# Two 16-head attention layers: heads in pairs in 32-partition strips, totals by a matrix of ones, division after the outputs

### What is the reference?

```python
# layer 1: causal, no biases          x, z = layernorm(x): (8, 256, 128)
scores = einsum('bhqd,bhkd->bhqk', q, k) / sqrt(8) + triu_mask(-1e8)
attn = softmax(scores, -1)
out = einsum('bhqk,bhkd->bhqd', attn, v)          # 16 heads of 8
x = x + einsum('bsv,mv->bsm', out, w_o)
...
# layer 7: weights mean(|W|) * sign(W), biases, no mask
att = softmax(einsum('bhtd,bhsd->bhts', q, k) * 8 ** -0.5, -1)
y = einsum('bhts,bhsd->bhtd', att, v)
x = x + binlinear(y, Wp, bp)
```

### What does the change do?

Queries, keys and values keep their layout, but a head is now found by its strip: heads 4j to 4j+3 lie in partitions 32j to 32j+31. The masked queries are made by one GpSimd operation for each sequence (4 masks instead of 16). A step handles two heads, c and c of the neighbouring strip. Their scores are products over 32 partitions each, into two banks. One VectorE reduction takes both heads' maxima; the exponentials are no longer summed and the probabilities no longer divided. ScalarE copies one head's transposed probabilities, VectorE the other's. Every second step the outputs of four heads are made in the four 32-column strips of one bank, and the same four matrices of probabilities are multiplied with 32 columns of ones into the other half of the bank, so that each output has its total at the same place. VectorE takes the reciprocal of the totals and multiplies. The steps of all 8 sequences form one unrolled chain of 64 pairs; the next sequence's projections are made in steps 1 and 3 of the one before, into bank 7, and there is no copy of the tokens. The one-head layer keeps its program in functions of its own. Cut to its core:

```diff
-                    for t in range(2):
-                        kw = 128 * (t + 1) if m.causal else T
-                        last = pe.matmul(sv[:, t, 0:kw], f.qm[:, par, h, t * 128:t * 128 + 128], f.k[:, par, 0:kw],
-                                         start=not m.causal, stop=True, skip_group_check=m.causal)
+            for t in range(2):
+                kw = 128 * (t + 1) if m.causal else T
+                for i, j in enumerate(h.groups):
+                    r = slice(32 * j, 32 * j + 32)
+                    last = pe.matmul(bank(M, 2 * (n % 2) + i)[:, t * T:t * T + kw],
+                                     f.qm[r, h.b % 2, h.c, t * 128:t * 128 + 128], f.k[r, h.b % 2, 0:kw],
+                                     start=not m.causal, stop=True, skip_group_check=m.causal)
...
-                    for kt in range(2):
-                        q0 = 128 * kt if m.causal else 0
-                        last = pe.matmul(ob[c:c + wd, q0:T], val, f.pt[:, h % 2, kt * T:kt * T + T - q0],
-                                         start=(kt == 0), stop=(kt == 1))
+            for o in (0, T):
+                for kt in range(2):
+                    q0 = 128 * kt if m.causal else 0
+                    for j in range(4):
+                        val = f.v[:, h.b % 2, kt, 4 * j + h.c, :] if o == 0 else f.ones
+                        last = pe.matmul(bank(M, 6)[32 * j:32 * j + 32, o + q0:o + T], val,
+                                         f.pt[:, h.block % 2, j, kt * T:kt * T + T - q0],
+                                         start=(kt == 0), stop=(kt == 1))
...
-                        last = nc.scalar.activation(f.p[:, h % 3, t, 0:kw],
-                                                    bank(M, 2 + h % 2)[:, t * T:t * T + kw], ACT.Exp,
-                                                    bias=f.ntop[:, h, t:t + 1], accum_out=f.total[:, h, t:t + 1])
+                    last = nc.scalar.activation(f.p[:, n % 3, i, t, 0:kw],
+                                                bank(M, 2 * (n % 2) + i)[:, t * T:t * T + kw], ACT.Exp,
+                                                bias=f.ntop[:, n % 2, 2 * i + t:2 * i + t + 1])
...
+            nc.vector.tensor_reduce(f.ntop[:, n % 2].rearrange("p (b t) -> p b t", b=2), two, AX.X, ALU.max,
+                                    negate=True).then_inc(S.maxed, 1)
+            nc.vector.tensor_copy(f.pt[:, h.block % 2, h.groups[1], 0:wd],
+                                  bank(M, 5, wd)).then_inc(S.copied_second, 1)
...
-                nc.vector.reciprocal(f.inv[:, h, :], f.total[:, h, :]).then_inc(S.inverted, 1)
-                for t in range(2):
-                    p = f.p[:, h % 3, t, 0:kw]
-                    last = nc.vector.tensor_scalar(p, p, f.inv[:, h, t:t + 1], None, ALU.mult)
+            nc.vector.reciprocal(f.inv, bank(M, 6)[:, T:2 * T]).then_inc(S.inverted, 1)
+            dve.wait_ge(S.inverted, h.block + 1)
+            nc.vector.tensor_tensor(f.ot[:, h.c, :], bank(M, 6)[:, 0:T], f.inv, ALU.mult).then_inc(S.divided, 1)
```

More of the change, by code:

```diff
@@ L79, in head_scale_mask @@
 def head_scale_mask():
[L81 to L84, removed]
+    return np.where(np.arange(D)[:, None] // 8 % 4 == np.arange(4), np.float32(8.0 ** -0.5), np.float32(0))
 class Parts:
@@ L770, in sp_stack @@
         sp_stack_hidden(M, sp, 0)
[L773 to L786, removed]
+PAIRS = 8 * B
@@ new lines, in heads_buffers, with __init__ @@
+def heads_buffers(M):
+    return arena(M, dict(q=(T,), k=(2, T), qm=(2, 4, T), v=(2, 2, 16, 32), ones=(32,), p=(3, 2, 2, T),
+                         pt=(2, 4, 2 * T), ntop=(2, 4), inv=(T,), ot=(4, T), wraw=(4, D), sgn=(D,), neg=(D,), wsum=(4,),
+                         wpad=(4, D), wt=(3, D), wo=(4, D)))
+class Pair:
+    def __init__(self, n):
+        self.n, self.b, self.x = n, n // 8, n % 8
+        self.c, self.block = self.x // 2, n // 2
+        self.groups = (0, 1) if n % 2 == 0 else (2, 3)
@@ new lines, in pe_binarised, with pe_heads, project_qk, project_v @@
+def pe_binarised(M, pe, m):
+    S, f = m.s, heads_buffers(M)
+    for i in range(3):
+        pe.wait_ge(S.binarised, i + 1)
+        pe.transpose(bank(M, 4)[:, i * D:i * D + D], f.wraw[:, i, :], M.ident[:]).then_inc(S.w_turned, 1)
+    pe.wait_ge(S.binarised, 4)
+    for i in range(4):
+        last = pe.transpose(bank(M, 5)[:, i * D:i * D + D], f.wpad[:, i, :], M.ident[:])
+    last.then_inc(S.w_turned, 1)
+    pe.wait_ge(S.w_ready, 2)
+def pe_heads(M, pe, m):
+    S, w, f = m.s, m.w, heads_buffers(M)
+    def project_qk(b):
+        if b >= 1:
+            pe.wait_ge(S.v, b)
+        if b >= 3:
+            pe.wait_ge(S.residual, b - 2)
+        for i, wt in ((0, w.q), (1, w.k)):
+            last = pe.matmul(bank(M, 7)[:, i * T:i * T + T], wt, M.z[:, b * T:b * T + T], start=True, stop=True)
+        last.then_inc(S.projected, 1)
+    def project_v(b):
+        pe.wait_ge(S.k, b + 1)
+        for t in range(2):
+            o = bank(M, 7)[:, t * D:t * D + D]
+            z = M.z[:, b * T + t * D:b * T + t * D + D]
+            last = pe.matmul(o, z, w.v, start=True, stop=not m.binary)
+            if m.binary:
+                last = pe.matmul(o, M.ones_row[:], w.bv, start=False, stop=True)
+        last.then_inc(S.projected, 1)
+    if m.binary:
+        pe_binarised(M, pe, m)
+    pe.wait_ge(S.zeroed, 1)
+    project_qk(0)
+    project_v(0)
+    for n in range(PAIRS + 6):
+        if n < PAIRS:
+            h = Pair(n)
+            if h.x == 0:
+                pe.wait_ge(S.k, h.b + 1)
+                pe.wait_ge(S.q_masked, h.b + 1)
+            if n >= 2:
+                pe.wait_ge(S.probs, n - 1)
+            if m.causal:
+                for i in range(2):
+                    pe.matmul(bank(M, 2 * (n % 2) + i), M.identb[:], M.cmask[:], start=True, stop=False,
+                              skip_group_check=True)
+            for t in range(2):
+                kw = 128 * (t + 1) if m.causal else T
[4 more added lines that the diff above has]
+                                     start=not m.causal, stop=True, skip_group_check=m.causal)
+            last.then_inc(S.scores, 1)
+            if h.x == 1 and h.b + 1 < B:
+                project_qk(h.b + 1)
+            if h.x == 3 and h.b + 1 < B:
+                project_v(h.b + 1)
+        if 0 <= n - 2 < PAIRS:
+            h = Pair(n - 2)
+            pe.wait_ge(S.probs, h.n + 1)
+            if h.n >= 1:
+                pe.wait_ge(S.copied_first, h.n)
+                pe.wait_ge(S.copied_second, h.n)
+            for i in range(2):
+                o = 0
+                for kt in range(2):
+                    for qt in range(kt if m.causal else 0, 2):
+                        last = pe.transpose(bank(M, 4 + i)[:, o:o + 128],
+                                            f.p[:, h.n % 3, i, qt, kt * 128:kt * 128 + 128], M.ident[:])
+                        o += 128
+            last.then_inc(S.turned, 1)
+        if 0 <= n - 4 < PAIRS and n % 2 == 0:
+            h = Pair(n - 4)
+            pe.wait_ge(S.copied_first, h.n + 2)
+            pe.wait_ge(S.copied_second, h.n + 2)
+            pe.wait_ge(S.v, h.b + 1)
+            if h.block >= 1:
+                pe.wait_ge(S.divided, h.block)
+            for o in (0, T):
+                for kt in range(2):
+                    q0 = 128 * kt if m.causal else 0
[4 more added lines that the diff above has]
+                                         start=(kt == 0), stop=(kt == 1))
+            last.then_inc(S.pv, 1)
+        if n >= 12 and n % 8 == 4:
+            b = n // 8 - 1
+            pe.wait_ge(S.divided, 4 * b + 4)
+            pe.wait_ge(S.v, min(b + 3, B))
+            for c in range(4):
+                last = pe.matmul(bank(M, 7, T), w.o[:, c, :], f.ot[:, c, :], start=(c == 0), stop=(c == 3))
+            last.then_inc(S.out_projected, 1)
@@ new lines, in act_heads, with take_qk, take_v @@
+def act_heads(M, act, m):
+    S, w, f, nc = m.s, m.w, heads_buffers(M), M.nc
+    def take_qk(b):
+        act.wait_ge(S.projected, 2 * b + 1)
+        pq = bank(M, 7)
+        if b >= 1:
+            act.wait_ge(S.q_masked, b)
+        if m.binary:
+            nc.scalar.activation(f.q, pq[:, 0:T], ACT.Identity, bias=w.bq).then_inc(S.q, 1)
+            nc.scalar.activation(f.k[:, b % 2], pq[:, T:2 * T], ACT.Identity, bias=w.bk).then_inc(S.k, 1)
+        else:
+            nc.scalar.copy(f.q, pq[:, 0:T]).then_inc(S.q, 1)
+            nc.scalar.copy(f.k[:, b % 2], pq[:, T:2 * T]).then_inc(S.k, 1)
+    def take_v(b):
+        act.wait_ge(S.projected, 2 * b + 2)
+        if b >= 2:
+            act.wait_ge(S.pv, 4 * (b - 1))
+        nc.scalar.copy(f.v[:, b % 2, :, :, 0:8],
+                       bank(M, 7, T).rearrange("p (t h e) -> p t h e", t=2, h=16)).then_inc(S.v, 1)
+    if m.binary:
+        for i in range(3):
+            act.wait_ge(S.w_turned, i + 1)
+        nc.scalar.copy(f.wt[:, 0:3, :].rearrange("p a b -> p (a b)"), bank(M, 4, 3 * D)).then_inc(S.w_ready, 1)
```

(187 more changed lines are left out.)

150 lines of the change are left out of this document (18 added, 132 removed).

### What did one profiled run look like?

One profiled execution on the slowest core, in us unless ns is written; L12 is line 12 of the kernel. 1 busy time (PEld: TensorE's weight loads), 2 busy tenths in 40 slices (PEclk: granted clock), 3 DMA queues, 4 the chain that ended last, 5 costly groups with the idle time before them and its releaser, 6 DMA issues.

```text
span 4843.6 us, 164846 instructions
## 1 busy us (share of the span) xinstructions
PE 4281.7 (88%) x66235; PEld 2961.0 (61%) x66235; DVE 2953.1 (61%) x5388; ACT 2789.5 (58%) x6175; POOL 3089.8 (64%) x1906
## 2 busy tenths in 40 slices
PE   7898999999999999977999999999999972769985
PEld 4565666666666666645666666666666641535554
DVE  5665666666666666735666676666666645245551
ACT  4555666666666666644666666666666641335552
POOL 1117888888888888825888888788887835121102
PEclk9999999999999999989999999999999985879997
DMA  2002333333333333311333333333333310300004
GB/s 64 0 0 74 90 106 95 99 97 91 104 89 108 89 101 95 90 46 55 90 108 93 96 104 86 106 91 101 98 93 102 88 43 0 106 13 0 0 1 124
DMA packets 349769, 367.30 MB, mean 76 GB/s; under 512 B 58737, under 2 KB 285042, under 8 KB 348786
## 3 DMA queue, kind: packets, MB, share of 16 engines
q1 hardware_dynamic: 338834, 348.92, 25.3%
q0 software_dynamic: 2048, 4.20, 0.3%
q10 hardware_dynamic: 8160, 3.93, 0.3%
HBM read 247.13 MB, written 109.71 MB: 74 GB/s over the span
## 4 chain that ended last, share of the span: by engine, by line
PE 33%; ACT 8%; issue 4%; DVE 3%; POOL 2%; SPq 2%; DMA 1%; ACTq 0%; DVEq 0%; POOLq 0%
PE banks L327 5%; PE banks L388 3%; PE banks L311 3%; PE banks L332 2%; PE banks L859 2%; PE banks L829 2%; PE banks L432 2%; PE banks L371 2%; PE banks L294 2%; PE banks L426 1%; ACT arena L463 1%; PE banks L1192 1%; PE banks L1212 1%; PE banks L842 1%; ACT ln_rs L469 1%
## 5 line engine op out<-in xcount | busy, mean ns | idle before, releaser
L639 POOL TENSOR_TENSOR arena<-arena 128x512 f32<-128x512 f32 x768 | 959.9, 1271 | 520.0 <-DVE arena L568 396.4
L644 POOL TENSOR_TENSOR arena<-arena 128x1024 f32<-128x1024 f32 x384 | 905.0, 2357 | 30.1
L641 POOL TENSOR_TENSOR arena<-arena 128x1024 f32<-128x1024 f32 x384 | 907.7, 2364 | 0.0
L327 PE MATMUL banks<-w_qk,arena 128*128 128x512 f32 x1536 | 738.0, 604 | 16.3 <-DVE arena L668 10.6
L442 ACT COPY arena<-banks 128x512 f32<-128x512 f32 x384 | 223.9, 583 | 799.6 <-PE banks L388 799.6
L568 DVE SCALAR_TENSOR_TENSOR arena<-arena,banks 128x512 f32<-128x512 f32 x768 | 493.6, 684 | 309.9 <-ACT arena L476 308.4
L561 DVE TENSOR_REDUCE arena<-arena 128x8 f32<-128x512 f32 x768 | 494.3, 679 | 84.5 <-ACT arena L458 83.9
L535 DVE TENSOR_REDUCE arena<-banks 128x8 f32<-128x512 f32 x384 | 265.0, 690 | 394.2 <-PE banks L311 390.0
L458 ACT ACTIVATE arena<-banks 128x512 f32<-128x512 f32 x768 | 446.7, 595 | 85.4 <-PE banks L327 73.4
L1006 POOL TENSOR_TENSOR arena<-arena,hmask 128x1024 f32<-128x1024 f32 x64 | 120.1, 1907 | 568.7 <-ACT arena L878 309.8
L327 PEld LDWEIGHTS banks<-w_qk,arena 128*128 128x128 f32 x1536 | 278.3, 194 | 274.0 <-issue 274.0
(11 more groups left out here) (204 smaller groups left out, 7745.7 us busy)
## 6 DMA issues: line engine op xcount, KB each, us to landing
v_rows<-arena SPq DMA_DIRECT2D x1536, 64.0 KB
arena<-v_rows SPq DMA_DIRECT2D x768, 128.0 KB, 2.6
arena<-v_rows SPq DMA_DIRECT2D x768, 112.0 KB, 2.4
arena<-in_moe_w SPq DMA_DIRECT2D x30, 515.5 KB, 3.8
w_qk<-in_stack_qk SPq DMA_DIRECT2D x48, 256.0 KB, 3.1
w_v<-in_stack_v SPq DMA_DIRECT2D x48, 128.0 KB, 3.4
w_o<-in_stack_o SPq DMA_DIRECT2D x12, 512.0 KB
w_w<-in_stack_w SPq DMA_DIRECT2D x12, 341.0 KB, 3.2
```

Of the source, the lines that this page charges most:

```text
L327: pe.matmul(bank(M, tile), f.sh[:, (s // G) % 2, o:o + 128], w.qk[:, g], start=True, stop=True).then_inc(S.qk, 1)
L639: nc.gpsimd.tensor_tensor(f.sined[:, :, :, half, :], x[:, :, :, 1 - half, :], sines[:, :, mine].unsqueeze(1).to_broadcast([D, GH, 4, DH // ...
L641: nc.gpsimd.tensor_tensor(rot, x.rearrange("p h t a d -> p h t (a d)"), cosines.unsqueeze(1).to_broadcast([D, GH, 4, DH]), ALU.mult).then_ ...
L644: nc.gpsimd.tensor_tensor(rot, rot, f.sined.rearrange("p h t a d -> p h t (a d)"), ALU.add).then_inc(S.rotated, 1)
```

### How fast was the old version?

| what | value |
|---|---|
| time, median of 3 (lowest to highest) | 4850.1 us (4849.73 to 4854.78) |
| the profiled execution's own time | 4845.42 us |
| its span | 4843.6 us |
| mean granted TensorE clock | 0.955 |
| busy over the span: PE, DVE, ACT, POOL | 88%, 61%, 58%, 64% |
| binary layer, 4307 to 4690 us: busy PE, DVE, ACT | 354.85, 215.50, 200.92 us of 383 |
| causal layer, 25 to 367 us: busy PE, DVE, ACT | 304.85, 213.12, 172.32 us of 342 |

### What was expected?

TensorE was taken to bound both layers, then to end together with VectorE at 3.2 us a binary and 3.05 us a causal pair; 323 us saved less some 13 gave 310 us, so 4540 us, range 4480 to 4640.

### Faster or slower?

New time over old: 0.9607, so faster.

The changed kernel takes 4663.7 us (4656.89 to 4666.32, 4 runs) against 4852.4 us of the kernel before in the same session: ratio 0.9607, 95% interval 0.959 to 0.9623, faster by 189 us. The forecast was 4540 us with a range of 4480 to 4640, so the direction holds and the size does not.

The account below looks back on a forecast made before the run.

Parts of the forecast that it names:

- TensorE bounds both layers before: Both attention layers of the kernel before: TensorE sets the time, busy 355 of 383 us (binary) and 305 of 342 (causal).
- The pair cost before: Cost of two heads in the kernel before: 5.98 us in the binary layer, 5.34 us in the causal one.
- Scores at 0.6 us a pair: TensorE's score products in side-by-side tiles: 0.6 us a pair, from four products of 0.275 us before.
- The outputs: TensorE's output products, doubled by the products with ones: 0.7 us a pair, from four of 0.258 us before.
- Projections: TensorE's projections in a binary pair after the change: 0.35 us.
- the 0.2 for it: TensorE's switches of tile shape: 0.2 us a pair, part of its total of about 3.1 us.
- TensorE and VectorE end together: Pair pace after the change: TensorE about 3.1 us, VectorE 3.0, with waits 3.2 binary and 3.05 causal.
- VectorE's work: VectorE's reduction, reciprocal, copy, product and residual: 3.0 us a pair, with a reciprocal of 256 columns at about 1.8 us.
- The sum: Saving over both layers: 64 x 2.75 + 64 x 2.3 = 323 us, less some 13 us: 310 us.
- The longer filling and draining: Start and end of the layers' chains of pairs: some 13 us taken off the saving.
- The other side: Tiles do not overlap: some 4700 us alone, 4880 us with VectorE's work and transposed banks serialised; slower had chance 0.04.
- ScalarE: ScalarE drops the totals and half the copies: from 3.1 us a pair to about 2.2.

### Why the prediction had the direction right and the size wrong

**Main cause of the outcome.** The change gains because products that lie in different strips of TensorE run side by side. Scores of two heads take 1.13 us instead of the 1.99 us that they take in one strip; the outputs and totals of four heads 1.93 instead of 7.07 us. With no two neighbouring score or output products in different strips, and the amount of work unchanged, the kernel took 5035.5 us, slower than before (4850.4); with them in different strips, 4663.7 us. The overlap is worth 372 us, of which at least 24 lie in the granted clock, which fell once a sequence in the binary layer of the kernel without it. The rest of the change costs about half of that: the products with ones alone are 16 passes of 0.215 us in a block, an estimate of 3.4 us a binary block where nothing overlaps.

**TensorE bounds both layers before.** Right. TensorE was busy for 356 of 387 us, and a head took 2.48 us in which TensorE had no gap.

**The pair cost before.** It was forecast on as 5.98 and 5.34 us by dividing each layer's window by 64. Like operations of neighbouring binary sequences stand 48.0 us apart, 6.0 a pair; in the causal layer the period is (367.3 - 75.8) / 7 = 41.6 us between residuals, 5.2 a pair. That is 8 us too much in the sum of both.

**Scores at 0.6 us a pair: the term that was mis-sized.** The prediction counted four score products a pair at 0.275 us, 1.1 us, and about halved that. The trace of the kernel before has x376 score passes over 94 heads, which is eight a pair: 2.2 us. Halved, that is the 1.07 us that a pair's scores now take up. The outputs were counted short in the same way, at 1.0 us a pair before where eight passes are 2.1; they were put at 0.7 us and take up 0.94 (half of 1.87). That miss is small only because four strips overlap better than the prediction took them to. Counted right, the three groups of a pair before are 2.2 + 1.2 + 2.1 = 5.5 us of busy time (from start to start, where groups do not overlap at their borders, two heads are 2 x 2.48 = 4.96). The prediction had 3.4 and put the missing 2.1 us down to projections, queueing and gaps. Projections were put at 0.35 and take about 0.56: with the reciprocal gone, a binary pair is bound by TensorE, and costs 3.02 us plain and 3.58 with projections. The transposes take 1.02 instead of 1.23, and whatever a switch of tile shape costs is contained in these figures, so the 0.2 for it came on top. Together TensorE needs 3.58 us where 3.1 was said. The Trainium skill, "TensorE: Matmul & The Clock Gate", section "Why this matters for your kernels", puts it as "K=32 single mm = same time as K=128; gain is tile concurrency"; the trace agrees, passes over 32 rows and over 128 rows both follow at about 0.215 us within a strip, and only passes in different strips come closer (two of the output stage start 6 to 7 ns apart).

**"TensorE and VectorE end together", with 0.1 us of waiting a pair: the step that failed.** VectorE's work was sized well (the reciprocal of 256 columns 1.75 us where 1.8 was said; 184.8 us in the binary layer is 2.9 a pair where 3.0 was said). But the two do not run beside each other at the pace of the slower. There is one output bank. The outputs of a block wait for the division of the block before; the division stands in VectorE's order behind a copy and the maxima, and the maxima wait for scores that TensorE makes behind the outputs before. Where projections come between scores and transposes, the copy waits for the transposes, and the projections are in the loop too. This loop takes 7.14 us a block where TensorE alone needs 6.04, so the wait is 0.5 us a pair and not 0.1; in the causal layer a pair takes 3.77 us, and 3.27 without the reciprocal. It is shown from both sides: without the reciprocal the kernel took 4585.4 us, 78 less; with a second one each block grew by 1.6 us and the kernel took 4857.6, 194 more; without the products with ones a block shrank by 0.87 us although TensorE had been waiting.

**The sum.** In the binary layer 4.1 us a pair (32.8 / 8) instead of 3.2 is 58 us; in the causal one, where two output projections start 194.95 - 164.77 = 30.2 us apart, 3.77 instead of 3.05, 46 us. With the 8 us of the cost before, some 10 us elsewhere in the program and 1 us of filling that is, within rounding, the 122 us between the forecast saving of 310 and the 188.5 us of the two spans. The longer filling and draining was well sized: 272.9 - 8 x 32.8 = 10.5 us against 386.7 - 8 x 48.0 = 2.7 in the binary layer, 253.1 - 8 x 30.2 = 11.5 against 338.1 - 8 x 41.6 = 5.3 in the causal one, 14 us where 13 was said.

**The other side.** Tiles that do not overlap at all were priced at some 4700 us alone, and 4880 us with the waits in line. The overlap is there, so it did not come; but the price was too low: 5035.5 us was measured. It had the same miscount, four score products and eight output products a pair where the trace has eight and sixteen passes.

**ScalarE** was said to fall to about 2.2 us a pair: 141.2 us over 64 is 2.2. It bounds nothing.

Not settled is what makes up the 10 us outside the two layers, where the program is nearly the same. Of the 8.3 us that a binary sequence took beside its heads before, about 4.9 were projections by TensorE's busy time (12.0 us in six output projections, 14.3 us in five sequences' queries, keys and values); so most of the 4 us saved there is, as an estimate, the lost drain.

### What carries over to other kernels?

Count the records in the trace against the products in the program before pricing one: busy time over count is the price of a pass, and a float32 product was two of them here. When products are packed into strips, go round the strips; the same products strip by strip cost 147 us more. And when one buffer is filled by one engine and emptied by another, write down the closed loop through it and add its parts: two engines that are each 65 to 90% busy were bound by such a loop, and then work taken from any link of it helps in full, until one engine is full.

### What did the runs show of the hardware?

- Passes of 256 columns follow at 0.215 us in one strip, whether they read 32 rows or 128. Round four 32-column strips the busy time of a pass is 0.060 us, a factor of 3.6. The Trainium skill, "TensorE: Matmul & The Clock Gate", section "Measured speedup vs the span model", has 2.38 for three column strips and 3.07 for four row strips, both with passes of 512 columns; the 3.6 here is for four column strips and 256.
- VectorE's reciprocal over 256 columns takes 1748 ns, a product of the same size 425 ns.
- The granted clock fell in places that looked harmless. With a second reciprocal, and so waits of 2.5 to 2.65 us before nearly every output stage, it was 0.76 over the binary layer, where waits of 0.9 to 1.03 us left it at 0.98. Over both attention layers the falls between its two levels, 2.4 and 1.2 GHz, cost about 90 us, nearly as much as the added work itself.
- It also fell where TensorE hardly waited: with the scores in one strip it was busy for 39.6 of each 40 us in the binary layer, and the clock was 0.87. It fell once a sequence, each time in the projection of the values, behind which the same transposes take 1.97 us instead of 1.09:

```profile
4340.00:4380.00 40.00, 39.63 (x273) 28.05 (x272) 22.45 (x26) 17.75 (x43) 1.90 (x1) 0.87 0.01 2
```
```profile
4301.82 1.09 PE L863 MATMUL banks<-ident,arena 128*128 128x128 f32 x8
...
4308.99 1.97 PE L863 MATMUL banks<-ident,arena 128*128 128x128 f32 x8
```

  The changed kernel has the same projection and kept its clock there. Before the fall TensorE had worked almost without a gap through scores in one strip, transposes, outputs and scores. Why the clock fell was not tested.
